# A one-core attention kernel: one statistic and root for a doubled layer norm, and 24-row copies for the first three heads

**Trace summary.** How to read it: one execution, slowest core, us unless ns; L and a number is a source line. 1 busy time by engine, 2 the same in 40 slices (tenths; PEclk the granted TensorE clock), 3 DMA queues, 4 the chain that set the end, 5 groups by cost and what they waited for, 6 DMA issues and landing times. The chain is left out here.

```text
span 1773.1 us, 57645 instructions
## 1 busy us (share of the span) xinstructions
PE 1603.9 (90%) x23272; PEld 1008.8 (57%) x23272; DVE 1388.6 (78%) x2768; ACT 1260.3 (71%) x2851; POOL 867.2 (49%) x1345
## 2 busy tenths in 40 slices
PE   4899999999999999869987699666999999999788
PEld 2266566666666666357764477443555555555452
DVE  4799999999999999358865788546788888888353
ACT  4388888888888888738972699523677877877640
POOL 3044444444444444457842678422376676676610
PEclk9699999999999999989998999886899999999897
DMA  1201211000000000001110011102001000000000
GB/s 41 91 19 39 72 60 34 20 16 16 16 16 16 16 16 2 1 1 35 41 33 1 13 36 39 22 2 95 31 30 35 28 21 30 26 21 17 3 1 24
DMA packets 32938, 47.66 MB, mean 27 GB/s; under 512 B 13468, under 2 KB 21134, under 8 KB 32672
## 3 DMA queue, kind: packets, MB, share of 16 engines
q1 hardware_dynamic: 29648, 37.32, 7.3%
q10 hardware_dynamic: 3024, 6.65, 1.0%
HBM read 25.86 MB, written 7.34 MB: 19 GB/s over the span
## 5 line engine op out<-in xcount | busy, mean ns | idle before, releaser
L452 DVE TENSOR_REDUCE mix_part_max<-mix_ps_max 128x1 f32<-128x512 f32 (+3 forms) x1664 | 985.1, 654 | 120.8 <-PE mix_ps_max L337 86.5
L424 ACT ACTIVATE mix_probs<-mix_ps_exp 128x512 f32<-128x512 f32 (+3 forms) x1664 | 829.8, 578 | 179.3 <-PE mix_ps_exp L365 129.9
L337 PE MATMUL mix_ps_max<-mix_KS,mix_QS 72*32 72x512 bf16 (+2 forms) x6656 | 711.6, 380 | 23.9 <-POOL mix_v_head L295 20.7
L365 PE MATMUL mix_ps_exp<-mix_QS,mix_KS 75*32 75x512 bf16 (+3 forms) x6656 | 708.0, 374 | 12.3 <-DMA mix_QS<-mix_m_rows 11.6
L391 PE MATMUL mix_ps_out<-mix_probs,mix_v_head 128*32 128x512 f32 (+5 forms) x3584 | 446.3, 545 | 1.3 <-ACT mix_probs L424 0.9
L337 PEld LDWEIGHTS mix_ps_max<-mix_KS,mix_QS 72*32 72x32 bf16 x6656 | 263.6, 97 | 250.3 <-DVE mix_part_max L452 117.3
L365 PEld LDWEIGHTS mix_ps_exp<-mix_QS,mix_KS 75*32 75x32 bf16 x6656 | 289.2, 98 | 157.0 <-issue 76.2
L264 POOL CAST mix_m_cols<-mix_neg_max 128x4 bf16<-128x4 f32 x128 | 23.8, 186 | 482.4 <-DVE mix_neg_max L458 480.3
L391 PEld LDWEIGHTS mix_ps_out<-mix_probs,mix_v_head 128*32 128x32 f32 x3584 | 173.1, 112 | 26.6 <-issue 4.2
L285 POOL TENSOR_TENSOR mix_halves<-mix_outs,mix_lower 64x512 f32<-64x512 f32 x128 | 163.3, 1276 | 10.2
L289 POOL TENSOR_TENSOR heads_out<-mix_halves,mix_lower 32x512 f32<-32x512 f32 x128 | 162.9, 1273 | 10.2
(11 more groups left out here) (228 smaller groups left out, 1995.0 us busy)
## 6 DMA issues: line engine op xcount, KB each, us to landing
mix_QS<-q_parts SPq DMA_DIRECT2D x90, 96.0 KB
mix_KS<-k_parts SPq DMA_DIRECT2D x90, 96.0 KB
local_v_shift<-local_v SPq DMA_DIRECT2D x62, 128.0 KB, 2.2
mix_QS<-mix_m_rows SPq DMA_DIRECT2D x384, 1.0 KB
q_parts<-heads_out ACTq DMA_DIRECT2D x6, 512.0 KB, 3.5
k_parts<-heads_out ACTq DMA_DIRECT2D x6, 512.0 KB, 5.2
wqkv<-in_wqkv SPq DMA_DIRECT2D x2, 768.0 KB
x<-in_x SPq DMA_DIRECT2D x4, 256.0 KB, 6.2
```

The lines of the kernel that those rows point to most:

```text
L337: mm = nc.tensor.matmul(out[r, 0:n], QS[0:ROWS, s, i * P + r.start:i * P + r.stop], KS[0:ROWS, s, key0:key0 + n], start=True, stop=not masked)
L365: mm = nc.tensor.matmul(out[r, 0:n], KS[0:KROWS, s, kb * P + r.start:kb * P + r.stop], QS[0:KROWS, s, c * CH + first * P:(c + 1) * CH], st ...
L424: nc.scalar.activation(probs[:, b % PROB_SLOTS, j, first * P:CH], ps_exp[unit_at[u] % EXP_SLOTS][:, 0:(TPC - first) * P], ACT.Exp, scale=S ...
L452: nc.vector.tensor_reduce(part_max[:, g % 2, j, part:part + 1], ps_max[k % MAX_SLOTS][:, 0:n], AX.X, ALU.max).then_inc(max_taken, 1)
```

**Starting point.**

| what | value |
|---|---|
| time, median of three runs (lowest, highest) | 1772.93 us (1771.41, 1780.91) |
| profiled execution: time, span | 1774.98 us, 1773.1 us |
| TensorE, VectorE, ScalarE, GpSimd busy, share of the span | 90%, 78%, 71%, 49% |
| granted TensorE clock, mean of the span | 0.948 |
| first copy into KS issued, first and second front | 35.38 us, 1210.60 us |
| ScalarE's load of its function table, before its scaling in the first front | 1.28 us |
| first store of the parts issued, first and second attention | 48.96 us, 1224.04 us |
| TensorE busy from 110 to 200 us and from 200 to 488 us | 89.68 of 90 us, 288.00 of 288 us |

**Computes.**

```python
x = L0_attn_z
xn = _layernorm(x, axis=-1)               # (x - m) / sqrt(v + 1e-5)
s = _L0_attn_ref(xn, ...)                 # zn = layernorm(xn) * ln_scale + ln_bias; qkv = zn @ w_qkv; softmax; xn + out @ w_proj + b
g = _silu(_L0_ffn_ref(xn, ...))           # two layers of local attention and a gated MLP
x = x + s * g
xn = _layernorm(x, axis=-1)
s = _L1_attn_ref(xn, w_qkv, w_out)        # causal, no norm of its own
g = _silu(_L1_ffn_ref(xn, ...))           # mixture of experts
x = x + s * g
```

**Change tried.** In the first front the inner norm isn't made: with the mean and variance v of the raw row, the norm of the norm is the raw row's with the root of v(1 + eps) + eps², so there is one statistic, one root and one scaling, on VectorE; the inner norm itself, which later stages read, is made tile by tile on GpSimd during the first attention. In both fronts head 0 is copied by six transfers of 24 rows; half of the queries' third parts go to GpSimd. Heads 1 and 2 are copied from SBUF in the attention as well, and the six stores of the parts are issued one after each of the first six kept maxima. TensorE no longer waits for the cleared value tile before its first matmul. The parts lie at the end of `heads_out`.

```diff
+    def rows(self, stack, h, g):
+        return stack[g * PARTS * HD:(g + 1) * PARTS * HD, h % STACKS, :]
+    def copy_keys(self, sp, mem, h):
+        for g in range(PARTS):
+            sp.dma_start(self.rows(self.KS, h, g), parts_of(mem, 1)[h * HD:(h + 1) * HD, :, :]).then_inc(
+                self.loads[h % STACKS], 16)
+    def copy_queries(self, sp, mem, h, g):
+        sp.dma_start(self.rows(self.QS, h, g), parts_of(mem, 0)[h * HD:(h + 1) * HD, g, :].unsqueeze(1).broadcast_to(
+            [HD, PARTS, T])).then_inc(self.loads[h % STACKS], 16)
...
# attention, SyncE
+            copy_rows(1)
             for g in range(STEPS):
                 load_max(g)
                 h, c = divmod(g, NC)
-                if g == 0:
-                    sp.wait_ge(heads.parts_stored, 2 * PARTS * 16)
-                    load_rows(1)
-                if c == NC - 2 and h + 2 < H:
-                    if h >= 1:
-                        sp.wait_ge(exp_scores, unit_at[units_before[h * NC] - 1] + 1)
+                if c == NC - 2 and h == 0:
+                    copy_rows(2)
+                elif c == NC - 2 and h + 2 < H:
+                    if h == 1:
+                        sp.wait_ge(heads.parts_stored, 2 * PARTS * 16)
+                    sp.wait_ge(exp_scores, unit_at[units_before[h * NC] - 1] + 1)
                     load_rows(h + 2)
# attention, GpSimd
+            def late_norm(i):
...
+                nc.gpsimd.tensor_scalar(late[1][:, i, :], late[0][:, i, :], mem.moments[:, i, 0:1],
+                                        mem.rstd[:, i:i + 1], ALU.subtract, ALU.mult).then_inc(normalised, 1)
...
+                        if late and NC <= splits < NC + NT:
+                            late_norm(splits - NC)
# attention, TensorE
-            pe.wait_ge(v_cleared, 3)
# attention, ScalarE
-            for n, dram in enumerate((mem.q_parts_dram, mem.k_parts_dram)):
-                for g in range(PARTS):
-                    act.dma_start(dram[g], parts_of(mem, n)[:, g, :]).then_inc(heads.parts_stored, 16)
+            def store_parts(i):
...
                     if k < 0:
                         keep_max(-1 - k)
+                        if -1 - k < 2 * PARTS:
+                            store_parts(-1 - k)
# project
+        factor, more = (1.0 + EPS, EPS * EPS) if first else (1.0, EPS)
...
-            for part, ready in enumerate((first_part[1], second_part[1], third_part[1])):
-                sp.wait_ge(ready, NC)
-                for g in range(PARTS):
-                    r = (g * PARTS + part) * HD
-                    sp.dma_start(heads.KS[r:r + HD, 0, :], parts[1][0:HD, part, :]).then_inc(heads.first_loaded, 16)
+            sp.wait_ge(third_part[1], NC)
+            heads.copy_keys(sp, mem, 0)
             for g, ready in enumerate((first_part[0], second_part[0], third_part[0])):
                 sp.wait_ge(ready, NC)
-                for part in range(PARTS):
-                    r = (g * PARTS + part) * HD
-                    sp.dma_start(heads.QS[r:r + HD, 0, :], parts[0][0:HD, g, :]).then_inc(heads.first_loaded, 16)
+                heads.copy_queries(sp, mem, 0, g)
...
+            for c in range(TPC // 2, TPC):
+                third(0, c)
...
             for c in range(NC):
-                if first:
-                    scale(c)
-                if c:
-                    part_one(0, c - 1)
                 widen(c)
+                part_one(1, c)
                 if c:
                     part_two(1, c - 1)
-                part_one(1, c)
-            part_one(0, NC - 1)
+                part_one(0, c)
...
             for i in range(NC + 3):
-                if i < NC and first:
-                    x_take(i)
-                if 1 <= i < NC + 1:
-                    if first:
-                        x_scale(i - 1)
-                    else:
-                        add_gate(i - 1)
+                if first and i < NC:
+                    take(i)
+                if first and 1 <= i < NC + 1:
+                    scale(i - 1)
+                if gates and 1 <= i < NC + 1:
+                    add_gate(i - 1)
                     take(i - 1)
...
-            for c in range(NC):
+            for c in range(TPC // 2):
                 third(0, c)
```

More of the change, by code:

```diff
@@ L130, in __init__, with attention @@
         self.KS = buffer(f"{name}_KS", [P, STACKS, T], BF16)
-        self.first_loaded = nc.alloc_semaphore(f"{name}_first_loaded")
+        self.loads = [nc.alloc_semaphore(f"{name}_loads{s}") for s in range(STACKS)]
         self.ones_set = nc.alloc_semaphore(f"{name}_ones_set")
         self.parts_stored = nc.alloc_semaphore(f"{name}_parts_stored")
-        self.sems = [self.first_loaded, self.ones_set, self.parts_stored]
+        self.sems = [*self.loads, self.ones_set, self.parts_stored]
+    def rows(self, stack, h, g):
[7 more added lines that the diff above has]
+            [HD, PARTS, T])).then_inc(self.loads[h % STACKS], 16)
+PARTS_AT = H * CH - PARTS * T
 def parts_of(mem, n):
     words = PARTS * T // 2
-    return mem.heads_out[:, n * words:(n + 1) * words].bitcast(BF16).rearrange("p (g t) -> p g t", g=PARTS)
-FIRST_LOADS = 2 * PARTS * PARTS
-def attention(nc, mem, name, causal, tables, heads):
+    at = PARTS_AT + n * words
+    return mem.heads_out[:, at:at + words].bitcast(BF16).rearrange("p (g t) -> p g t", g=PARTS)
+def attention(nc, mem, name, causal, tables, heads, late=None):
     units = attention_units(causal)
@@ L192, in attention @@
         ps_out = ctx.enter_context(nc.psum_tensor(f"{name}_ps_out", [P, CH], F32))
-        loads = [sem(f"loads{s}") for s in range(STACKS)]
+        loads = heads.loads
+        half_set, rooted, normalised = sem("half_set"), sem("rooted"), sem("normalised")
         v_cleared = sem("v_cleared")
@@ L219, in load_rows @@
                 for g in range(PARTS):
[L220 to L223, removed]
+                    sp.dma_start(heads.rows(QS, h, g), mem.q_parts_dram[g, rows, :].unsqueeze(1).broadcast_to(
+                        [HD, PARTS, T])).then_inc(loads[s], 16)
+                    sp.dma_start(heads.rows(KS, h, g), mem.k_parts_dram[:, rows, :].rearrange(
+                        "n d t -> d n t")).then_inc(loads[s], 16)
             def load_max(g):
@@ L230, in load_max, with copy_rows @@
                         "o (j p) -> o j p", p=P), m_rows[part * TPC:(part + 1) * TPC, g % 2, :]).then_inc(m_loaded[g % 2], 16)
+            def copy_rows(h):
+                heads.copy_keys(sp, mem, h)
+                for g in range(PARTS):
+                    heads.copy_queries(sp, mem, h, g)
+            copy_rows(1)
             for g in range(STEPS):
@@ L276, in fold_out @@
                 pool.wait_ge(out_taken, g + 1)
-                if g == 0:
+                if h * CH == PARTS_AT and c == 0:
                     pool.wait_ge(heads.parts_stored, 2 * PARTS * 16)
@@ L280, in fold_out @@
                 pool.wait_ge(v_staged, min(H, g // NC + 2))
+                if late and splits >= NC:
+                    pool.wait_ge(normalised, min(NT, splits - NC + 1))
                 if g:
@@ L298, in _ @@
             stage_v(1)
+            if late:
+                nc.gpsimd.memset(mem.minus_half[:], -0.5).then_inc(half_set, 1)
+                nc.gpsimd.tensor_scalar(mem.rstd[:, :], mem.moments[:, :, 1], 1.0, EPS, ALU.mult,
+                                        ALU.add).then_inc(half_set, 1)
+            def late_norm(i):
+                if i == 0:
+                    pool.wait_ge(half_set, 2)
+                    nc.gpsimd.tensor_tensor(mem.rstd[:, :], mem.rstd[:, :], mem.minus_half[:, :],
+                                            ALU.pow).then_inc(rooted, 1)
+                    pool.wait_ge(rooted, 1)
+                nc.gpsimd.tensor_scalar(late[1][:, i, :], late[0][:, i, :], mem.moments[:, i, 0:1],
+                                        mem.rstd[:, i:i + 1], ALU.subtract, ALU.mult).then_inc(normalised, 1)
             def fold_next(folds, splits):
@@ L327, in max_tile @@
                 s, i = h % STACKS, c * TPC + j
[L328 to L331, removed]
+                if k == tiles_before[h * NC]:
+                    pe.wait_ge(loads[s], n_load * (h // STACKS + 1))
                 if k >= MAX_SLOTS:
@@ L432, in save @@
                 nc.scalar.activation(outs[:, g % OUT_SLOTS, :], ps_out[:, :], ACT.Copy).then_inc(out_taken, 1)
-            for n, dram in enumerate((mem.q_parts_dram, mem.k_parts_dram)):
-                for g in range(PARTS):
-                    act.dma_start(dram[g], parts_of(mem, n)[:, g, :]).then_inc(heads.parts_stored, 16)
+            def store_parts(i):
+                n, g = divmod(i, PARTS)
+                act.dma_start((mem.q_parts_dram, mem.k_parts_dram)[n][g], parts_of(mem, n)[:, g, :]).then_inc(
+                    heads.parts_stored, 16)
             for u in range(NU):
@@ L508, in gpsimd, with project @@
                                     ALU.pow).then_inc(self.rstd_ready, 1)
```

(61 more changed lines are left out.)

**Outcome.** About level: a run takes 0.42% more time than it did.

The changed kernel takes 1781.55 us (median of 20 runs, 1777.82 to 1785.72) against 1771.22 us for the kernel before in the same runs. The ratio is 1.0042, with a 95% interval from 1.0026 to 1.0058: slower by about 0.4%. The profiled execution took 1783.30 us, its span is 1781.2 us.

A forecast was written before the change was run, and what follows sets the result against it. TensorE bounds all after the two fronts, where it stands nearly idle, so front savings carry to the end: 10 us + 2 x 5.4 us, about 21 us, less 2 us for stores, gives 1754 us, 8 times in 10 between 1746 and 1765 us.

The forecast's parts named there:

- 21 us less 2 us: Both fronts: 10 us from the norm plus 2 x 5.4 us from copies; 2 us taken back for stores issued beside maxima.
- nine issues take 5.96 us, 0.66 us each ... six take about 4 us: Head 0's copies, both fronts: fewer issues save 8 us less 2.6 us for a later key start, 5.4 us each.
- The stores as the way to the other side: Attention: twelve stores delay twelve maxima, TensorE waits some 2.2 us each, 26 us in all, about 1778 us; no separate chance.
- The norm: First front: one norm lets transposes start 6.4 us earlier, less 1.28 us table load; body to first key copy another 5 us.
- 2.6 us for the later start: Both fronts: the keys' three copies start only after the last third part, at 1213.2 us instead of 1210.6 us in the second.
- The second front: Second front: merging head 0's copies brings the first scores 5.4 us sooner, 8 us less 2.6 us.
- GpSimd's late norm: First attention: the inner norm's 16 tiles on GpSimd should hide, since it is half idle.

**Why the prediction was wrong.**

It forecast 1754 us, faster by 21 us less 2 us; measured was 1781.55 us against 1771.22 us, slower. Two things failed: the six merged copies were priced as bare issues, and the copies of heads 1 and 2 weren't priced at all. The second is the main cause of the loss.

**The step that failed: "nine issues take 5.96 us, 0.66 us each ... six take about 4 us".** The prediction priced a copy by its issue alone, whatever its bytes, so six copies of 96 KB should have saved 5.4 us over eighteen of 32 KB in each front. For the small copies that price was right: the issue of a query copy took 0.62 us each time. But 32 KB in the 0.66 us from one issue to the next is already about 50 GB/s, and from eight neighbouring partitions the larger copies got no more: a 96 KB query copy held the queue for 1.88 us (median), three times as long. From the first key copy to the first scores the first front took 13.8 us, with three times as many transfers before 14.85 us; the first scores were forecast about 15 us earlier and came 6.8 us earlier. With the eighteen copies put back (and heads 1 and 2 loaded from DRAM as before) the first scores came at 40.77 us, with the six at 44.55 us: the larger transfers cost, since they have to wait until all parts are made. With the copies reading every fourth partition, which takes other rows than the head's, the six issues did take 4.4 us, and the first scores came 14.1 us sooner in the first front and 3.4 us sooner in the second than before: 17.5 us of the 21 us of the sum. So what failed is the missing price of the bytes at the source, not the price of an issue.

**The main cause of the slower kernel: the copies of heads 1 and 2 from SBUF.** The prediction gave them no price. At about 50 GB/s each head's six copies occupy SyncE's queue for 8 to 10 us, and the rows of the maxima, on which TensorE waits, stand behind them. TensorE's wait for those rows grew from 11.6 us to 21.9 us, one gap of 6.64 us was followed by 8 us at half clock, and the second attention took 11.75 us longer up to its last maxima. With all six stores issued when the attention starts the kernel took 1778.21 us; with these copies then replaced by loads from DRAM, and nothing else, 1764.79 us, with the wait at 10.4 us instead of 23.0 us. With all copies of heads 0 to 2 reading every fourth partition instead of eight neighbours (other data, the same bytes) the changed kernel took 1747.91 us instead of 1781.55 us, and the wait was 9.9 us; some 14 us of that gain are head 0's copies in the two fronts.

**The stores as the way to the other side.** The direction of that rival came true, its mechanism not: maxima were delayed, but not by the stores. With all six stores issued at the attention's start, as before, the kernel still took 1778.21 us and waited 23.0 us for the maxima's rows; with the stores left beside the maxima and the copies reading every fourth partition it waited 9.9 us. That the rival's 1778 us lies near the measured time is luck.

**The norm.** This part held in the main. The transposes were forecast 6.4 us earlier and came 5.0 us earlier, since they then waited for the last table loaded from DRAM; the table load on ScalarE fell behind them as said. From the transposes to the first key copy it took 19.9 us, where 15.4 us plus 2.6 us for the later start were forecast; the table load's 1.28 us is in it. With the eighteen copies and the loads as before, the rest of the change took 1761.09 us against 1775.51 us; 9.5 us of that are seen before the first scores, and 5.0 us in the last stretch, which the change doesn't touch.

**The second front.** Forecast 5.4 us sooner; it was 3.39 us later from its transposes to the first scores. The copies gave 1.2 us (13.46 us after 14.71 us), and their start moved back by 4.6 us (20.0 us after the transposes instead of 15.4 us), 2 us more than forecast. The timeline shows where most of these 2 us come from: ScalarE now makes a chunk's second part behind the next chunk's first, so GpSimd's third part of the first chunk starts 1.9 us later (9.39 us after the transposes instead of 7.50 us), GpSimd's root for the last chunk stands behind it, and VectorE's scaling of that chunk waits 1.83 us for the root. The prediction left the new order out. With the eighteen copies put back the first key copy was still 1.7 us later than before; a run with the old order alone wasn't made.

**GpSimd's late norm** was to hide, and nothing speaks against it: with it and without the copies of heads 1 and 2 the stretch from the first scores to the second front was 1141.77 us, before 1145.01 us.

What stays open: the span's last stretch, after the last maxima, took 163.51 us here, 166.53 us before and 160.06 us with every fourth partition, though its code is the same; over all profiled executions it lies between 159.7 and 166.5 us. The granted clock of the last 90 to 97 us was 0.85, 0.85 and 0.91. Why it differs isn't shown, and up to 7 us of a difference between two profiled executions can lie there.

**What to carry to other kernels.**

Before merging transfers to save issues, ask what the larger ones get from the partitions they read: here 32 KB in each 0.66 us was already about all that eight neighbouring partitions gave, and larger transfers only started later and held the queue longer. A copy off the critical path isn't free if something that the bottleneck waits for stands behind it in the same queue. Where rows of a small group are to be copied often, it is worth trying other partitions for them before merging transfers: every fourth partition instead of neighbours took 33.6 us off the changed kernel. These runs copied other rows than the head's; a kernel that lays the heads' rows out so wasn't made.

**What the runs showed of the hardware that was not expected.**

The rate of a copy from SBUF depended on the places of its eight source partitions: about 50 GB/s for neighbours, 109 GB/s for steps of 2 and 16, and 140 GB/s for a step of 4, where the issues set the pace (single slices of 0.3 us reached 218 GB/s). The issue of a query copy of 96 KB took 0.67 us (median) from every fourth partition and 1.88 us from neighbours, so the time in which SyncE issues can be the time of the data; head 0's three key copies, issued first, took 2.51 us together, the three query copies behind them 5.74 us. And after a gap of 6.64 us TensorE's granted clock was 0.50 for the 8 us that followed, so that here a wait cost more than its length.
